# Tridiagonal step with an unnormalised reflector: p formed ahead of the dots, x one operation behind them

## The diff under test

With sigma (SG), x and the unit vector e the reflector was applied in normalised form. Now h = sigma e - x is written beside x in F, the dots are those of h with y and with the current column (both columns of YC), p is formed from y and the column by pd and gv ahead of the dots, and x takes a single operation behind them. The column is formed on VectorE from the row matrix in PSUM, and xms on VectorE too; GpSimd's cols, xsb, xms, gam and gr are gone, and so is the dot in bank 5 that gave the pivot (r11). The dot x'y, which only the tridiagonal entries need, has a one-row matmul of its own. The row matrices come from `transpose` where they came from a matmul with the identity. ScalarE does p_term ahead of the root, and x_term waits for the column. F has four columns a step where it had three.

```diff
...
@@ -462,16 +451,21 @@
             A1 = LQ[0:N, 0:N]
             ch.link(STT(out=A1, in0=A1, scalar=0.5, in1=ident[0:N, 0:N], op0=ALU.mult, op1=ALU.subtract))
             ch.wait()
-            dve.tensor_copy(F[0:N - 1, 3:4], A1[0:N - 1, N - 1:N]).then_inc(s_x, 1)
+            ch.mark(dve.tensor_copy(YC[0:N - 1, 0, 1:2], A1[0:N - 1, N - 2:N - 1]))
+            dve.tensor_copy(F[0:N - 1, 4:5], A1[0:N - 1, N - 1:N]).then_inc(s_x, 1)
             DX, AX_ = bank[3], bank[7]
-            y1, xy, r11 = bank[4][:, 0:STEPS], bank[4][:, 128:128 + STEPS], bank[5][:, 0:STEPS]
+            RX = bank[6], bank[1]
+            dv, cv, xy = bank[4][:, 0:STEPS], bank[4][:, 128:128 + STEPS], bank[5][:, 0:STEPS]
             def x_(k, n):
-                return F[0:n, 3 * k + 3:3 * k + 4]
+                return F[0:n, 4 * k + 4:4 * k + 5]
+            def p_(k, n):
+                return F[0:n, 4 * k + 6:4 * k + 7]
             lo, w, wk, t0, t1 = (bi[:, i:i + 1] for i in range(5))
@@ -811,6 +805,7 @@
                 ROW = LR[0:1, :]
                 ch.mark(TT(ROW[:, 1:LEAF], SB[0:1, 0:LEAF - 1], SB[0:1, 0:LEAF - 1], ALU.mult))
                 ch.mark(dve.tensor_copy(ROW[:, LEAF + 1:2 * LEAF + 1], SG[0:1, 0:LEAF]))
+                dve.wait_ge(s_xy, LEAF_AT)
                 ch.wait(back=1)
                 ch.link(TT(ROW[:, 1:LEAF], ROW[:, 1:LEAF], xy[0:1, 0:LEAF - 1], ALU.mult))
@@ -854,76 +849,69 @@
                 leaf_part(k, 0)
                 dve.wait_ge(s_sq, k + 1)
-                ch.mark(TS(sgh[0:m, c], DX[0:m, 2:3], 0.0, 0.5, ALU.is_lt, ALU.subtract))
+                ch.mark(TS(sgh[0:m, c], DX[0:m, 3:4], 0.0, 0.5, ALU.is_lt, ALU.subtract))
+                leaf_part(k, 1)
                 if k > 0:
                     dve.wait_ge(s_qg, k)
+                    dve.wait_ge(s_colp, k)
+                    STT(out=YC[0:m, k, 1:2], in0=qg[0:m, k - 1:k], scalar=RX[(k - 1) % 2][0:m, n:n + 1],
+                        in1=colp[0:m, c], op0=ALU.mult, op1=ALU.subtract, reverse1=True).then_inc(s_col, 1)
+                leaf_part(k, 2)
+                ch.wait()
+                ch.mark(STT(out=SG[0:m, c], in0=sq[0:m, c], scalar=1e-9, in1=sgh[0:m, c], op0=ALU.max, op1=ALU.mult))
                 dve.wait_ge(s_ax, k + 1)
                 if k > 0:
-                    ch.mark(STT(out=av[0:m, c], in0=x_(k - 1, m), scalar=DX[0:m, 1:2], in1=AX_[0:m, 0:1],
+                    ch.mark(STT(out=av[0:m, c], in0=x_(k - 1, m), scalar=DX[0:m, 2:3], in1=AX_[0:m, 0:1],
                                 op0=ALU.mult, op1=ALU.subtract, reverse1=True))
-                    ch.wait(back=1)
-                else:
-                    ch.wait()
-                ch.mark(STT(out=SG[0:m, c], in0=sq[0:m, c], scalar=1e-9, in1=sgh[0:m, c], op0=ALU.max, op1=ALU.mult))
-                leaf_part(k, 1)
+                ch.wait(back=1 if k > 0 else 0)
+                ch.mark(STT(out=F[0:m, 4 * k + 5:4 * k + 6], in0=F[0:m, 4 * k + 3:4 * k + 4], scalar=SG[0:m, c],
+                            in1=x_(k, m), op0=ALU.mult, op1=ALU.subtract, reverse1=True))
+                ch.wait()
                 if k > 0:
-                    ch.wait(back=1)
-                    STT(out=yv[0:m, c], in0=qg[0:m, k - 1:k], scalar=DX[0:m, 0:1], in1=av[0:m, c],
+                    dve.wait_ge(s_col, k)
+                    STT(out=YC[0:m, k, 0:1], in0=qg[0:m, k - 1:k], scalar=DX[0:m, 0:1], in1=av[0:m, c],
                         op0=ALU.mult, op1=ALU.subtract, reverse1=True).then_inc(s_y, 1)
                 else:
-                    dve.tensor_copy(yv[0:m, c], AX_[0:m, 0:1]).then_inc(s_y, 1)
+                    dve.tensor_copy(YC[0:m, k, 0:1], AX_[0:m, 0:1]).then_inc(s_y, 1)
+                leaf_part(k, 3)
+                ch.mark(dve.reciprocal(SB[0:m, c], SG[0:m, c]))
+                ch.mark(STT(out=wv[0:m, c], in0=SG[0:m, c], scalar=DX[0:m, 3:4], in1=SG[0:m, c],
+                            op0=ALU.subtract, op1=ALU.mult))
+                leaf_part(k, 4)
+                ch.wait(back=1)
+                dve.wait_ge(s_y, k + 1)
+                ch.mark(TT(um[0:m, c], YC[0:m, k, 0:1], SB[0:m, c], ALU.mult))
+                ch.wait(back=1)
+                ch.mark(dve.reciprocal(gv[0:m, c], wv[0:m, c]))
+                leaf_part(k, 5)
+                ch.mark(STT(out=pd[0:n, c], in0=YC[0:n, k, 1:2], scalar=SG[0:n, c], in1=YC[0:n, k, 0:1],
+                            op0=ALU.mult, op1=ALU.subtract, reverse1=True))
+                leaf_part(k, 6)
+                ch.wait(back=1)
+                ch.mark(TS(xms[0:n, c], x_(k, n), SB[0:n, c], gv[0:n, c], ALU.mult, ALU.mult))
+                ch.wait(back=1)
+                TT(p_(k, n), pd[0:n, c], gv[0:n, c], ALU.mult).then_inc(s_pg, 1)
+                leaf_part(k, 7)
                 ch.wait()
-                ch.mark(TT(v1[0:m, c], DX[0:m, 2:3], SG[0:m, c], ALU.subtract))
-                dve.reciprocal(SB[0:m, c], SG[0:m, c]).then_inc(s_sb, 1)
-                leaf_part(k, 2)
-                ch.wait()
-                dve.reciprocal(rv[0:m, c], v1[0:m, c]).then_inc(s_rv, 1)
-                leaf_part(k, 3)
-                dve.wait_ge(s_sb, k + 1)
-                dve.wait_ge(s_y, k + 1)
-                ch.mark(TT(um[0:m, c], yv[0:m, c], SB[0:m, c], ALU.mult))
-                dve.wait_ge(s_rv, k + 1)
-                leaf_part(k, 4)
-                if k > 0:
-                    dve.wait_ge(s_col, k)
-                ch.wait()
-                ch.mark(TT(dm[0:n, c], cols[0:n, c] if k > 0 else A1[0:n, n:n + 1], um[0:n, c], ALU.subtract))
-                leaf_part(k, 5)
                 dve.wait_ge(s_dy, k + 1)
-                ch.mark(STT(out=nw[0:m, c], in0=SB[0:m, c], scalar=xy[0:m, c], in1=y1[0:m, c],
-                            op0=ALU.mult, op1=ALU.subtract))
-                ch.wait(back=1)
-                TT(F[0:n, 3 * k + 4:3 * k + 5], dm[0:n, c], rv[0:n, c], ALU.mult).then_inc(s_pg, 1)
-                leaf_part(k, 6)
-                ch.wait()
-                dve.wait_ge(s_xms, k + 1)
-                STT(out=x_(k + 1, n), in0=xms[0:n, c], scalar=nw[0:n, c], in1=um[0:n, c],
-                    op0=ALU.mult, op1=ALU.add).then_inc(s_x, 1)
-                leaf_part(k, 7)
-                dve.wait_ge(s_rr, k + 1)
-                ch.mark(STT(out=q1[0:m, c], in0=SG[0:m, c], scalar=r11[0:m, c], in1=y1[0:m, c],
-                            op0=ALU.mult, op1=ALU.subtract))
+                STT(out=x_(k + 1, n), in0=xms[0:n, c], scalar=dv[0:n, c], in1=um[0:n, c],
+                    op0=ALU.mult, op1=ALU.subtract, reverse1=True).then_inc(s_x, 1)
+                ch.mark(STT(out=t2[0:m, c], in0=SG[0:m, c], scalar=cv[0:m, c], in1=dv[0:m, c],
+                            op0=ALU.mult, op1=ALU.subtract, reverse1=True))
                 leaf_part(k, 8)
                 ch.wait()
-                ch.mark(TT(q2[0:m, c], q1[0:m, c], nw[0:m, c], ALU.add))
+                ch.mark(STT(out=k2[0:m, c], in0=t2[0:m, c], scalar=gv[0:m, c], in1=gv[0:m, c], op0=ALU.mult, op1=ALU.mult))
                 leaf_part(k, 9)
                 ch.wait()
-                dve.wait_ge(s_gr, 2 * k + 2)
-                ch.mark(STT(out=k2[0:m, c], in0=q2[0:m, c], scalar=-1.0, in1=gr[0:m, c], op0=ALU.mult, op1=ALU.mult))
+                dve.wait_ge(s_pg, k + 1)
+                STT(out=qg[0:n, c], in0=x_(k, n), scalar=k2[0:n, c], in1=p_(k, n),
+                    op0=ALU.mult, op1=ALU.subtract, reverse1=True).then_inc(s_qg, 1)
                 leaf_part(k, 10)
-                ch.wait()
-                dve.wait_ge(s_pg, k + 1)
-                STT(out=qg[0:n, c], in0=x_(k, n), scalar=k2[0:n, c], in1=F[0:n, 3 * k + 4:3 * k + 5],
-                    op0=ALU.mult, op1=ALU.add).then_inc(s_qg, 1)
                 leaf_part(k, 11)
             lc.wait()
@@ -940,11 +928,12 @@
             dve.wait_ge(s_end, 1)
             ch.mark(dve.tensor_copy(TR[0:1, 0:1], bank[3][0:1, 16:17]))
+            dve.wait_ge(s_xy, STEPS)
             ch.wait(back=3)
             ch.link(TT(TR[0:1, 1:1 + STEPS], TR[0:1, 1:1 + STEPS], xy[0:1, :], ALU.mult))
             TS(TR[0:1, 0:N], TR[0:1, 0:N], 1.0, None, ALU.add).then_inc(s_T, 1)
-            X = F[:, 3:3 + 3 * STEPS].rearrange("p (k g) -> p k g", g=3)[0:N, :, 0]
+            X = F[:, 4:4 + 4 * STEPS].rearrange("p (k g) -> p k g", g=4)[0:N, :, 0]
             ch.mark(TT(V[0:N, :], X, SB[0:N, :], ALU.mult))
             ch.wait()
             TT(V[0:N, :], ident[0:N, 1:N - 1][:, ::-1], V[0:N, :], ALU.subtract).then_inc(s_V, 1)
@@ -1365,12 +1354,15 @@
                     act.wait_ge(s_A, k - 1)
                 act.wait_ge(s_row, k + 1)
                 act.activation(RPS[0:n, k % 2, 0:n], bank[0][0:n, 0:n], ACT.Copy,
-                               scale=F[0:n, 3 * k + 3:3 * k + 4]).then_inc(s_rx, 1)
+                               scale=F[0:n, 4 * k + 4:4 * k + 5]).then_inc(s_rx, 1)
             def x_term(k):
                 n = N - 2 - k
-                act.wait_ge(s_qg, k + 1)
```

(67 more changed lines are left out.)

## What the kernel has to compute

```python
degv = A.sum(axis=0) + A.sum(axis=1) - jnp.diagonal(A)      # A: 120 x 120
dinv = degv ** (-0.5)
Ln = dinv[:, None] * (jnp.diag(degv) - A) * dinv[None, :]
_, U = jnp.linalg.eigh(Ln)
agg = jnp.einsum('vn,bvd->bnd', U, features)                 # features: layernorm and relu of x
h = jax.nn.relu(agg @ W1 + b1)
out = h @ W2 + b2
...                                                          # non-local attention block on out gives z
return jnp.einsum('nv,bvd->bnd', U, z) + z
```

## Where the time went without the edit

| | |
|---|---|
| time, median of 3 runs | 766.1 us (765.95 to 766.71) |
| profiled execution: span of the slowest core | 764.3 us (cores 761.7 to 764.3) |
| busy: PE / PEld / DVE / ACT / POOL | 393.8 / 314.7 / 693.3 / 246.2 / 280.2 us |
| chain that ended last | DVE 51%, issue 22%, PE 20%, ACT 3% |
| granted TensorE clock, median of each die | 0.912, 0.914 |
| first and last sigma in the leaf steps and after (SG) | 104.7 us, 405.4 us |

### Its profile

The page is one execution under the profiler, slowest core; times in us unless marked ns, Lnnn a source line. Parts: engine busy times, 40 slices in busy tenths (PEclk is TensorE's granted clock), DMA queues, the critical chain, the costliest instruction groups (busy, mean ns, idle before and its releaser), DMA issues.

```text
span 764.3 us, 14224 instructions; the slowest of 8 cores (761.7 to 764.3 us)
## 1 busy us (share of the span) xinstructions
PE 393.8 (52%) x2444; PEld 314.7 (41%) x2444; DVE 693.3 (91%) x4984; ACT 246.2 (32%) x965; POOL 280.2 (37%) x1166
## 2 busy tenths in 40 slices
PE   4882047776655544333225316620000179999996
PEld 3772046665544433222113215410000058877873
DVE  6788999999999999999998999999999848888883
ACT  1220023333333343334332219920000034454552
POOL 2551035655555555555552003320000014434432
PEclk9999999999999999999999999975555569999999
DMA  4000000000000000000000003300000001122111
GB/s 87 1 2 0 0 2 1 2 2 1 3 2 0 3 1 3 2 1 3 2 1 2 13 0 91 105 1 0 0 0 0 0 1 52 53 56 75 52 53 52
DMA packets 9406, 13.88 MB, mean 18 GB/s; under 512 B 2666, under 2 KB 3298, under 8 KB 9315
## 3 DMA queue, kind: packets, MB, share of 16 engines
q1 hardware_dynamic: 9315, 12.97, 6.3%
HBM read 9.03 MB, written 3.93 MB: 17 GB/s over the span
## 4 chain that ended last, share of the span: by engine, by line
DVE 51%; issue 22%; PE 20%; ACT 3%; DMA 2%; POOL 1%; DVEq 0%; POOLq 0%; ACTq 0%; SPq 0%
PE bank L1913 9%; DVE yv L873 3%; DVE F L906 2%; DVE dm L894 2%; DMA xin<-in_x_dram 2%; DVE av L864 2%; DVE F L901 2%; DVE sgh L857 2%; PE bank L1978 2%; DVE q L911 2%; DVE nw L898 2%; DVE lf L695 2%; DVE k L920 1%; DVE rv L882 1%; DVE qg L925 1%
## 5 line engine op out<-in xcount | busy, mean ns | idle before, releaser
L1405 ACT ACTIVATE sq<-bank 119x1 f32<-119x1 f32 (+58 forms) x118 | 19.5, 166 | 269.2 <-PE bank L1780 269.2
L1788 PE MATMUL bank<-F,yv 119*119 119x2 f32 (+58 forms) x236 | 42.8, 250 | 107.0 <-DVE yv L873 106.9
L1788 PEld LDWEIGHTS bank<-F,yv 119*119 119x119 f32 (+58 forms) x236 | 32.5, 192 | 128.2 <-DVE yv L873 128.1
L1760 PE MATMUL bank<-C,F 118*118 118x118 f32 (+58 forms) x236 | 53.5, 322 | 44.7 <-DVE F L901 44.5
L1699 POOL TENSOR_TENSOR outL<-outA,outH 121x512 fp32r<-121x512 f32 x16 | 20.7, 1291 | 135.4 <-DVE outH L424 135.4
L1599 POOL TENSOR_TENSOR colp<-LQ,RPS 118x1 f32<-118x1 f32 (+58 forms) x117 | 21.8, 187 | 110.5 <-ACT RPS L1367 110.5
L1760 PEld LDWEIGHTS bank<-C,F 118*118 118x118 f32 (+58 forms) x236 | 32.2, 191 | 54.8 <-DVE F L901 54.7
L1685 POOL TENSOR_TENSOR prn<-pr,rsum 128x512 f32<-128x512 f32 x32 | 33.2, 1057 | 55.9 <-DVE rsum L1315 55.9
L1768 PE MATMUL bank<-C,F 118*118 118x118 f32 (+58 forms) x236 | 51.4, 313 | 0.0
L1878 PE MATMUL bank<-C,ev 120*120 120x120 f32 x1 | 0.5, 456 | 86.2 <-DVE bi L971 86.2
L1784 PE MATMUL bank<-F,LQ 119*119 119x1 f32 (+58 forms) x236 | 40.5, 240 | 0.0
(11 more groups left out here) (552 smaller groups left out, 1824.2 us busy)
## 6 DMA issues: line engine op xcount, KB each, us to landing
xin<-in_x_dram SPq DMA_DIRECT2D x16, 240.0 KB, 2.9
xres<-in_x_dram SPq DMA_DIRECT2D x16, 240.0 KB, 3.0
out_dram<-res SPq DMA_DIRECT2D x16, 240.0 KB, 2.7
w_sb<-in_L_gnn_W_dram SPq DMA_DIRECT2D x2, 256.0 KB
C<-consts_dram SPq DMA_DIRECT2D x1, 326.0 KB, 4.3
gwb<-in_L_gnn_g_w_dram SPq DMA_DIRECT2D x1, 60.0 KB
thb<-in_L_gnn_th_w_dram SPq DMA_DIRECT2D x1, 60.0 KB
phb<-in_L_gnn_ph_w_dram SPq DMA_DIRECT2D x1, 60.0 KB
```

Of the source, the lines that this page charges most:

```text
L1760: mm(bank[0][0:n, 0:n], spread(F[0:n, 3 * k + 4:3 * k + 5], n), ident[0:n, 0:n], start=True, stop=True).then_inc(s_row, 1)
L1788: mm(bank[4][0:m, k:k + 129:128], spread(yv[0:m, k:k + 1], m), F[0:m, 3 * k + 2:3 * k + 4], start=True, stop=True).then_inc(s_dy, 1)
```

## Timing with the edit

Change in run time: +5.9%.

| | before | changed |
|---|---|---|
| time, median | 766.3 us | 811.7 us (811.0 to 811.9, 4 runs) |
| ratio to before, 95% interval | | 1.0591 (1.0576 to 1.0606) |
| span of the slowest core, profiled execution | 764.3 us | 809.8 us (cores 807.7 to 809.8) |
| busy PE / PEld / DVE / ACT / POOL | 393.8 / 314.7 / 693.3 / 246.2 / 280.2 us | 374.3 / 283.2 / 737.6 / 261.6 / 186.1 us |
| granted clock, cores | 0.907 to 0.920 | 0.914 to 0.924 |

A forecast was written before the change was run, and what follows sets the result against it. The prediction took VectorE to set almost all of the tridiagonal reduction; from 766.1 us it took 6.4 (early steps) and 2.0 (first leaf steps) and added 5.8 (leaf steps): 763.5 us, range 748 to 777 us.

The forecast's parts named there:

- VectorE alone bounds the leaf steps: Leaf steps, roughly 96: only VectorE's own issue counts; from 240 to 300 us it is busy 59.04 of 60.00 us.
- The early steps gain 0.4 us each, 6.4 us in all: First 16 steps, without leaf work between operations: rows run while x is made, one-pass transposes, no nw; 6.4 us gained.
- The first leaf steps gain 2 us more: First large leaf steps: a further gain of 2 us beside that of the early steps.
- In the leaf steps the change costs one more operation at 0.07 us, less saved stalls: Roughly 96 leaf steps: 17 VectorE operations where 16 were, less 0.01 us of stalls; 0.06 us a step, 5.8 us lost.
- The 0.1 us stall of y behind h: VectorE, each leaf step: h must be complete before y issues, a stall of about 0.1 us, set against saved waits.
- the pair nw to x: Leaf steps: the serial pair nw to x goes, counted among the savings set against the new stalls.
- An operation takes 0.07 us of issue, a scalar_tensor_tensor that reads PSUM 0.13 us: VectorE issue prices in the leaf steps: 0.07 us an operation, 0.13 us for a scalar_tensor_tensor that reads PSUM.
- The strongest way to the slower side was 770.2 us: 96 leaf steps: no stall saved, new column at full 0.13 us; 12.5 us lost against 8.4 us gained, 770.2 us.

## Looking back

### Why the change made the kernel slower, and why the forecast of a small gain was wrong

**The main cause.** In each step VectorE must go from the dots of x to y, and the change put more in front of y: the new column, then sigma and av, then h = x - sigma e, and y waits until h is complete. Before, y did not depend on sigma and stood 0.30 us behind sigma's sign; in the changed kernel it stands 0.63 us behind it. Over the 96 leaf steps this stretch took 33.6 us before and 73.8 us changed; these 40.2 us are most of the 45.4 us by which the kernel became slower (766.3 to 811.7 us). By the distances between starts, h with the wait behind it holds 23.3 of them, the column 14.2, and leaf operations that now stand ahead of y 4.2; the rest became 1.5 us shorter.

The kernel before with sigma put ahead of av, an h that nobody reads, and y waiting for it took 810.2 us, 43.2 us more. In its leaf steps the stretch from sign to y went from 33.6 to 73.6 us and everything behind y became 2.7 us shorter. So one added operation, together with the new order and the new wait, is enough for a loss of this size. It isn't the changed kernel in small, though: there the column fills the gap between sign and sigma, which is empty here.

**Two readings of the same time, which no run separates in full.** An operation with a per-partition scalar operand (one value per partition, read from memory) takes 0.13 us from its start to the next where one without takes 0.07. One more operation and six more such operands a step make 0.43 us, 41 us in the leaf steps, about what was lost. The other reading is the chain of results: a reader with nothing between it and the operation that it waits for starts 0.23 to 0.25 us behind it, and y now stands behind three such links (sign to sigma, sigma to h, h to y): 0.70 us where nothing fills the first, 0.63 us in the changed kernel. The runs show that neither price can simply be added up. Six such operands put into the kernel before cost 23.3 us and not 35 to 42. With column and xms back on GpSimd, two operations and three such operands less on VectorE, the changed kernel took 821.1 us, 9.4 us more: sigma stood 0.25 us behind its sign with nothing between them and 0.20 us with the column, and p 0.29 us behind pd without xms and 0.31 us with it. With y freed from the wait for h it took 800.8 us, and with h formed on GpSimd 799.5 us, as y then stood 0.23 us behind av, for which it waits too. No run brought the changed kernel nearer to 766 us than that, and another order of the operations ahead of y wasn't tried.

**Step by step, what was forecast:**

- *VectorE alone bounds the leaf steps.* The traces bear it out. From 240 to 300 us it was busy 59.04 us before and 58.68 us after, and what left TensorE and GpSimd there (29.06 to 26.11 us and 34.40 to 16.02 us) brought nothing. But busy is not the same as limited by the number of operations: it ended 615 of them before and 548 after.
- *The early steps gain 0.4 us each, 6.4 us in all, since rows run while x is made, transposes need one pass and nw is gone.* The mechanism was right and the balance wrong. Over steps 1 to 14 the stretch from y to x fell from 18.9 to 15.1 us and that from x to the next sign from 18.0 to 16.0, 5.8 us; the row product went from two passes of 0.68 us to one of 0.50. But the stretch ahead of y grew from 7.3 to 13.8 us and took 6.5 us back. The forecast summed the gains behind y and left out what stood ahead of it.
- *The first leaf steps gain 2 us more.* They lost: the first eight took 26.0 us before and 28.4 us changed.
- *In the leaf steps the change costs one more operation at 0.07 us, less saved stalls: 0.06 us a step, 5.8 us.* This is the step that failed: it was 41.8 us, 0.44 us a step. The 0.1 us stall of y behind h had been named, and the trace shows it (0.23 against 0.13 us between their starts), but it was set off in full against waits for GpSimd, and the pair nw to x, that were said to go. From y to x nothing was given back: the leaf steps went from 107.2 to 115.1 us there, and from x to the next sign from 148.6 to 142.2. The exchange of operations was counted as one more at 0.07 us, with nothing for the six added per-partition operands and nothing for a y that now comes last in a chain of sigma and h.
- *An operation takes 0.07 us of issue, a scalar_tensor_tensor that reads PSUM 0.13 us.* The numbers were right, the reason wrong. The longer one has a per-partition scalar operand. With six such operands put into operations of the kernel before that had none it took 789.6 us instead of 766.4, and with the same instructions and immediates 766.7 us. The change has 12 such operands a step where there were 6, and xms, with two, takes 0.18 us. From y to x, where xms, wv and pd came and nw and dm went, these prices cancel: of the 7.9 us added there, 4.6 lie between y and the start behind it, and 3.4 are 48 leaf operations that moved in.
- *The strongest way to the slower side was 770.2 us,* with the column at its full issue and no stall saved. The direction was right; it priced one operation by issue, and the kernel took 41 us more than that.

A third explanation, that GpSimd's update of the matrix holds VectorE's y, is small. In the changed kernel's leaf steps 93 of 96 y operations overlap an update, and they last 0.28 us on average; before, 28 did, and y lasted 0.21 us in the others. This is at most the 4.6 us just named. Over all of VectorE's operations in the leaf steps, the durations beyond each one's shortest add up to 22 us after and 27 before.

The Trainium skill, in "VectorE: DVE Perf Modes", under the TRN2 errata, says that SBUF latency is exposed between instructions, a fixed cost for each. Where one instruction reads the other's result the traces agree: 0.23 to 0.25 us from start to start with nothing between them. Where it doesn't, they show no such cost: 0.07 us, or 0.13 us behind an operation with a per-partition scalar operand. The same page, under "The DRAIN you can't avoid", says that a semaphore behind each of eight copies costs nothing extra. For these operations of one column the measurement differs and decides: y stood 0.23 us behind h with the wait and 0.13 us without it, and the kernel took 811.7 and 800.8 us.

### What to carry to other kernels

On a chain of tiny VectorE operations, write the starts down and mark which wait for a result: such a link costs about the same whether an independent operation stands in it or not (0.20 us from sign to sigma with one, 0.25 us with none), so put independent work into the links and no new link ahead of what the other engines wait for. Fewer operations between two points is no gain if those that are left depend on each other, and here a shortcut behind y wasn't worth an operation that y had to wait for. Count per-partition scalar operands, not only operations: a product with a tensor of one column is cheaper than one with a [P, 1] scalar.

### What the runs showed of the hardware that had not been expected

- A per-partition scalar operand adds about 0.06 us to the issue of a VectorE operation on one column: 0.08 us behind dm without one, 0.14 us with one, 0.18 us behind xms with two. An immediate adds nothing (766.7 us for the kernel, against 766.4). Six of them a step cost 23.3 us in 118 steps, 0.033 us each: nearly half hides in waits.
- VectorE operations with two SBUF inputs are held while GpSimd updates the matrix: in an early step of the changed kernel with column and xms back on GpSimd, h took 0.45 us in place of 0.20 and ended with the update. One with a single SBUF input wasn't held: the reciprocal of sigma in the changed kernel took 0.15 us with and without an update beside it. The Trainium skill, "GPSIMD Engine Reference", section 1, lists this contention for instructions with two SBUF inputs; the trace agrees with it.
- A transpose on TensorE of a broadcast column is one pass of 0.50 us at 105 rows, and the product with the identity two passes of 0.68 us together at 104.
